# V's copies shared by two engines, M's second groups moved to another PSUM bank, and one reordered POOL step in the preparation of a fused cross-attention and FFN kernel

## What was changed

Six edits, all in the preparation:

- `warm` multiplies a new tile of zeros that DVE sets first (`warm_sb`) and no longer the identity that POOL builds; the counts go from 7 and 2 to 8 and 1.
- The transposed context is written in two tiles, T0 and H1; DVE copies the first half, ACT the second.
- M's groups 2 and 3 of batch element 0 are written in the two banks of S0 (`M0.23`), and no longer in T1 and H0, which V occupies before them; other results change tile accordingly.
- ACT copies V's odd heads (rows 64 to 127), DVE the even ones; PE waits for both before VW.
- DVE makes x's low part before its V copies, where it was after them.
- POOL normalizes both tiles of the first pair before w1's fourth piece is dequantized.

```diff
-    order = [("ctxT", "T0"), ("K0", "T1"), ("K1", "H0"), ("WQ0", "H1"), ("WQ1", "T0"), ("XT0", "S1"), ("V0", "T1"), ("V1", "H0"),
-             ("M0.0", "H1"), ("M0.1", "T0"), ("M0.2", "T1"), ("M0.3", "H0"), ("VW0.2", "H1"), ("VW0.0", "T0"), ("S0.0", "S0"), ("S0.1", "S1"),
-             ("VW0.1", "T1"), ("XT1", "S1"), ("M1.0", "H0"), ("M1.1", "H1"), ("PT0.0", "S0"), ("M1.2", "T0"), ("M1.3", "T1"), ("PT0.1", "S1"),
-             ("VW1.0", "H0"), ("AO0.0", "T0"), ("AO0.1", "T1"), ("S1.0", "S0"), ("S1.1", "S1"), ("HT0", "H0"), ("VW1.1", "T0"), ("VW1.2", "T1")]
+    order = [("ctxT0", "T0"), ("ctxT1", "H1"), ("K0", "T1"), ("K1", "H0"), ("WQ0", "H1"), ("WQ1", "T0"), ("XT0", "S1"), ("V0", "T1"), ("V1", "H0"),
+             ("M0.0", "H1"), ("M0.1", "T0"), ("M0.23", "S0"), ("VW0.2", "T1"), ("VW0.0", "H0"), ("S0.0", "S0"), ("S0.1", "S1"),
+             ("VW0.1", "T1"), ("XT1", "S1"), ("M1.0", "H1"), ("M1.1", "T0"), ("PT0.0", "S0"), ("M1.2", "H0"), ("M1.3", "T1"), ("PT0.1", "S1"),
+             ("VW1.0", "H1"), ("AO0.0", "T0"), ("AO0.1", "T1"), ("S1.0", "S0"), ("S1.1", "S1"), ("HT0", "H0"), ("VW1.1", "T0"), ("VW1.2", "T1")]
     for a in range(1, NA):
         if a > 1:
             order += [(f"S{a}.0", "S0"), (f"S{a}.1", "S1"), (f"F2.{a - 2}.1", "T1"), (f"HT{a - 1}", "S0")]
...
         ident = sb("ident", [P, P])
         neg_half = sb("neg_half", [P, NT])
+        warm_sb = sb("warm_sb", [P, P])
         table_probe = sb("table_probe", [P, 1])
         bn1, mv1 = sb("bn1", [P, NT, 6]), sb("mv1", [P, NT, 2])
...
         def m_heads(m, b, n):
             return m[:, b, n // 2, :, :].rearrange("p h (k e j) -> p (h k) e j", k=K // 2, e=2)[:, :, n % 2, :]
+
+        def m_home(b, n):
+            if b == 0 and n >= 2:
+                return "M0.23", (n - 2) * BANK
+            return f"M{b}.{n}", 0
+
         def f32(t):
             return t.bitcast(F32)
...
         bias_rows = [sem(f"bias_rows{b}") for b in range(B)]
         stored = sem("stored")
-        zeroed, ident_ready, vT_zeroed, probs_ready = sem("zeroed"), sem("ident_ready"), sem("vT_zeroed"), sem("probs_ready")
+        warm_ready, v_even_done, zeroed, ident_ready, vT_zeroed, probs_ready = sem("warm_ready"), sem("v_even_done"), sem("zeroed"), sem("ident_ready"), sem("vT_zeroed"), sem("probs_ready")
         half_ready, b2_done = sem("half_ready"), sem("b2_done")
         ctxT_done, kT_done, vT_done, wqT_done, neg_sum_done = sem("ctxT_done"), sem("kT_done"), sem("vT_done"), sem("wqT_done"), sem("neg_sum_done")
         bo_hi_done, bo_split = sem("bo_hi_done"), sem("bo_split")
...
                 pool.wait_ge(b2_in, 16)
                 nc.gpsimd.tensor_scalar(b2_half[:, :], b2_half[:, :], 0.5, None, ALU.mult).then_inc(b2_done, 1)
                 pool.wait_ge(s1_in, 16 * C)
-                for n in range(2 * C):
+                for n in range(2 * C - 1):
                     dequantize_w1(n)
                 normalize(0, 0)
                 normalize(0, 1)
+                dequantize_w1(2 * C - 1)
                 for n in range(2 * C):
                     lower_w1(n)
                 rsqrt1(1)
...
                     ins.then_inc(freed[place[f"WQ{n}"][0]], 1)
                 def m_hi_part(b, n):
-                    r = wait_filled(act, f"M{b}.{n}")
-                    nc.scalar.activation(m_heads(m_hi, b, n), r[:, 0:HALF].rearrange("p (k j) -> p k j", k=K), ACT.Copy,
+                    name, at = m_home(b, n)
+                    r = wait_filled(act, name)
+                    nc.scalar.activation(m_heads(m_hi, b, n), r[:, at:at + HALF].rearrange("p (k j) -> p k j", k=K), ACT.Copy,
                                          scale=DH ** -0.5 / D).then_inc(m_hi_done, 1)
                 def vw_hi_part(b, n):
                     r = wait_filled(act, f"VW{b}.{n}")
                     m0, m1 = b * JC + 2 * n, b * JC + min(2 * n + 2, JC)
                     nc.scalar.activation(flat(vw_hi[:, m0:m1, :]), r[:, 0:(m1 - m0) * D], ACT.Copy).then_inc(vw_hi_done, 1)
+
+                def place_v(n):
+
+                    name = f"V{n}"
+                    r = wait_filled(act, name)[:, 0:2 * BJ].rearrange("p (k b j) -> p k b j", k=2, b=B)
+                    two = slice(2 * n, 2 * n + 2)
+                    nc.scalar.activation(v_cols[DH:P, two, :, J:PAIR], r[DH:P, :, :, :], ACT.Copy).then_inc(freed[place[name][0]], 1)
                 def x_hi(a):
                     r = wait_filled(act, f"XT{a}")
...
                     act.wait_ge(w1_done, n + 1)
                     nc.scalar.activation(w1_hi[:, c, cols], w1_sb[:, c, cols], ACT.Copy).then_inc(w1_hi_done, 1)
+                r = wait_filled(act, "ctxT1")
+                nc.scalar.activation(ctxT[:, 1, :], r[0:CC, 0:BJ], ACT.Copy).then_inc(freed["H1"], 1)
                 place_k(0)
                 place_k(1)
                 center_wq(0)
                 center_wq(1)
                 x_hi(0)
+                act.wait_ge(vT_zeroed, 1)
+                place_v(0)
+                place_v(1)
                 for n in range(4):
                     m_hi_part(0, n)
                 act.wait_ge(bo_in, 16)
...
                     name = f"V{n}"
                     r = wait_filled(dve, name)[:, 0:2 * BJ].rearrange("p (k b j) -> p k b j", k=2, b=B)
                     two = slice(2 * n, 2 * n + 2)
-                    nc.vector.tensor_copy(v_cols[0:DH, two, :, 0:J], r[0:DH, :, :, :])
-                    nc.vector.tensor_copy(v_cols[DH:P, two, :, J:PAIR], r[DH:P, :, :, :]).then_inc(freed[place[name][0]], 1)
+                    nc.vector.tensor_copy(v_cols[0:DH, two, :, 0:J], r[0:DH, :, :, :]).then_inc(v_even_done, 1)
                 def sum_wq(n):
                     r = wait_filled(dve, f"WQ{n}")
...
                 def m_lo_part(b, n):
                     dve.wait_ge(m_hi_done, 4 * b + n + 1)
-                    bank = place[f"M{b}.{n}"][0]
-                    nc.vector.scalar_tensor_tensor(m_heads(m_lo, b, n), ps[bank][:, 0:HALF].rearrange("p (k j) -> p k j", k=K), DH ** -0.5 / D,
-                                                   f32(m_heads(m_hi, b, n)), ALU.mult, ALU.subtract).then_inc(freed[bank], 1)
+                    name, at = m_home(b, n)
+                    bank = place[name][0]
+                    ins = nc.vector.scalar_tensor_tensor(m_heads(m_lo, b, n), ps[bank][:, at:at + HALF].rearrange("p (k j) -> p k j", k=K), DH ** -0.5 / D,
+                                                         f32(m_heads(m_hi, b, n)), ALU.mult, ALU.subtract)
+                    if (b, n) != (0, 2):
+                        ins.then_inc(freed[bank], 1)
                 def vw_lo_part(b, n):
                     dve.wait_ge(vw_hi_done, vw_order.index((b, n)) + 1)
...
                     two = slice(2 * p, 2 * p + 2)
                     nc.vector.tensor_tensor(y_lo[:, two, :], y[:, two, :], f32(y_hi[:, two, :]), ALU.subtract).then_inc(y_lo_done, 1)
-                r = wait_filled(dve, "ctxT")
-                nc.vector.tensor_copy(ctxT[:, :, :], r[0:CC, 0:2 * BJ].rearrange("p (n j) -> p n j", n=2)).then_inc(freed["T0"], 1)
+                nc.vector.memset(warm_sb[:, :], 0.0).then_inc(warm_ready, 1)
+                r = wait_filled(dve, "ctxT0")
+                nc.vector.tensor_copy(ctxT[:, 0, :], r[0:CC, 0:BJ]).then_inc(freed["T0"], 1)
                 sum_wq(0)
                 sum_wq(1)
                 stats1(0)
                 dve.wait_ge(vT_zeroed, 1)
+                x_lo(0)
                 place_v(0)
                 place_v(1)
-                x_lo(0)
                 for n in range(4):
                     m_lo_part(0, n)
                 dve.wait_ge(bo_hi_done, 1)
...
                 def warm(n):
                     for _ in range(n):
-                        mm(ps["S1"][:, 0:P], ident[:, :], ident[:, :], start=True, stop=True)
+                        mm(ps["S1"][:, 0:P], warm_sb[:, :], warm_sb[:, :], start=True, stop=True)
                 def project(what, n, weight):
                     r = emptied(f"{what}{n}")
...
                 def make_m(b, c):
-                    names = [f"M{b}.{2 * c + e}" for e in range(2)]
-                    rs = [emptied(name) for name in names]
+                    homes = [m_home(b, 2 * c + e) for e in range(2)]
+                    rs = [emptied(name) for name, _ in homes]
                     ins = [None, None]
                     for k in range(K):
                         for e in range(2):
                             rows = slice(e * DH, (e + 1) * DH)
-                            ins[e] = mm(rs[e][:, k * J:(k + 1) * J], wqT[rows, k, c * P:(c + 1) * P], kT[rows, k, b, :], start=True, stop=True)
+                            ins[e] = mm(rs[e][:, homes[e][1] + k * J:homes[e][1] + (k + 1) * J], wqT[rows, k, c * P:(c + 1) * P], kT[rows, k, b, :], start=True, stop=True)
                     for e in range(2):
-                        fill(names[e], ins[e])
+                        if homes[e][0] != homes[1][0] or e == 1:
```

(19 more changed lines are left out.)

## The program it belongs to

```
x: 2 x 1024 x 256 (16 tiles of 128 tokens); ctx: 2 x 77 x 192; 8 heads of 64; F = 1024
h   = layernorm(x)
q   = h @ Wq ; k = ctx @ Wk ; v = ctx @ Wv
x   = x + softmax(q k^T / 8) v @ Wo + bo            (per head)
h   = layernorm(x) * gamma + beta
w1  = (fc1_q - 128) * fc1_scales ; w2 = (fc2_q - 128) * fc2_scales   (groups of 128 rows)
out = x + 0.5 * (silu(h @ w1 + b1) @ w2 + b2)
```

## Baseline

| what | value |
|---|---|
| time, median of 3 runs | 193.17 us (192.78 to 193.65) |
| profiled execution: its own time, its span | 193.64 us, 191.9 us |
| PE busy | 184.8 us (96% of the span) |
| DVE, ACT, POOL busy | 124.4, 121.7, 116.0 us |
| chain of work that ended last | PE 85%, DVE 12%, issue 1% |
| context's copy (L595) | at 5.41, 0.47 us |
| K projected, first group | starts at 6.11 us |
| M for batch element 0: first pair of groups, second pair | start at 12.52 and 14.03 us |
| V's four copies on DVE (L491, L492) | 11.94 to 13.88 us |
| first score matmul | starts at 16.75 us |
| fourth piece of w1 dequantized (L291) | ends at 23.41 us |
| first FC2 product, after w2's low part | starts at 50.6 us |

### One profiled run, no edit

One profiled execution on the slowest core, in us unless ns is written; L12 is line 12 of the kernel. 1 busy time (PEld: TensorE's weight loads), 2 busy tenths in 40 slices (PEclk: granted clock), 3 DMA queues, 4 the chain that ended last, 5 costly groups with the idle time before them and its releaser, 6 DMA issues.

```text
span 191.9 us, 3879 instructions
## 1 busy us (share of the span) xinstructions
PE 184.8 (96%) x1502; PEld 181.4 (95%) x1502; DVE 124.4 (65%) x262; ACT 121.7 (63%) x227; POOL 116.0 (60%) x159
## 2 busy tenths in 40 slices
PE   6999989989899999999999999999999999999994
PEld 6989879789899999999999999999999999999894
DVE  0097997999969464964496558846693668165441
ACT  3157790499918981898378935895289717952580
POOL 5031997459983977098708962597449663768020
PEclk9999999999999999999999999999999999999999
DMA  6995793000000100010001000100001000100101
GB/s 168 318 406 148 219 388 110 2 0 4 2 0 0 58 0 0 3 55 0 3 0 55 3 0 0 33 29 0 0 19 40 0 3 0 55 3 0 55 3 55
DMA packets 9480, 10.72 MB, mean 56 GB/s; under 512 B 2268, under 2 KB 8183, under 8 KB 9335
## 3 DMA queue, kind: packets, MB, share of 16 engines
q1 hardware_dynamic: 8837, 9.70, 15.2%
q10 hardware_dynamic: 626, 0.79, 1.5%
HBM read 8.38 MB, written 2.10 MB: 55 GB/s over the span
## 4 chain that ended last, share of the span: by engine, by line
PE 85%; DVE 12%; issue 1%; ACT 0%; POOL 0%; POOLq 0%
PE T L801 22%; PE H L789 20%; PE S L756 13%; PE T L777 13%; PE S L763 4%; PE S L710 3%; PE S L688 2%; DVE w_lo L587 2%; PE T L740 2%; DVE hT_lo L569 1%; DVE q_sb L581 1%; PE H L740 1%; PE T L729 1%; PE T L695 1%; DVE smax L520 1%
## 5 line engine op out<-in xcount | busy, mean ns | idle before, releaser
L286 POOL TENSOR_TENSOR y_lo<-y,y_hi 128x512 fp32r<-128x512 f32 x28 | 37.5, 1363 | 3.0 <-ACT y_hi L397 2.9
L254 POOL TENSOR_TENSOR probs<-probs,rsum 128x616 f32<-128x616 f32 x16 | 19.1, 1218 | 32.3 <-DVE rsum L539 32.3
L789 PE MATMUL H<-hT_hi,w_hi 128*128 128x256 f32 x128 | 37.2, 291 | 1.2 <-issue 0.8
L801 PE MATMUL T<-w_hi,y_hi 128*128 128x256 f32 x128 | 36.8, 288 | 0.5 <-DVE w_lo L587 0.5
L801 PE MATMUL T<-w_lo,y_hi 128*128 128x256 f32 x128 | 35.7, 279 | 0.0
L801 PE MATMUL T<-w_hi,y_lo 128*128 128x256 f32 x128 | 35.7, 279 | 0.0
L789 PE MATMUL H<-hT_hi,w_lo 128*128 128x256 f32 x128 | 35.7, 279 | 0.0
L789 PE MATMUL H<-hT_lo,w_hi 128*128 128x256 f32 x128 | 35.6, 278 | 0.0
L393 ACT ACTIVATE y<-H,vec 128x256 f32<-128x256 f32 x64 | 26.6, 468 | 8.3 <-PE H L789 8.3
L366 ACT ACTIVATE probs<-probs,rstd 128x616 f32<-128x616 f32 x16 | 12.9, 807 | 27.4 <-DVE probs L527 27.4
L789 PEld LDWEIGHTS H<-hT_hi,w_hi 128*128 128x128 f32 x128 | 24.1, 188 | 1.8 <-issue 1.2
(11 more groups left out here) (119 smaller groups left out, 461.3 us busy)
## 6 DMA issues: line engine op xcount, KB each, us to landing
q_sb<-in_L_ffn_fc_q SPq DMA_DIRECT2D x2, 1024.0 KB, 8.1
out_x<-x_sb SPq DMA_DIRECT2D x16, 128.0 KB, 1.8
x_sb<-in_x SPq DMA_DIRECT2D x7, 256.0 KB, 8.2
s_sb<-in_L_ffn_fc_scales SPq DMA_DIRECT2D x2, 512.0 KB, 11.4
s_sb<-in_L_ffn_fc_scales SPq DMA_DIRECT2D x1, 1024.0 KB, 7.8
wq_sb<-in_L_xattn_Wq SPq DMA_DIRECT2D x1, 512.0 KB, 5.7
wo_sb<-in_L_xattn_Wo SPq DMA_DIRECT2D x1, 512.0 KB, 8.2
wk_sb<-in_L_xattn_Wk ACTq DMA_DIRECT2D x1, 384.0 KB, 4.3
```

The lines of the kernel that those rows point to most:

```text
L254: nc.gpsimd.tensor_tensor(p, p, rsum[:, j, :].unsqueeze(2).to_broadcast([P, HEADS, J]), ALU.mult).then_inc(norm_done, 1)
L286: nc.gpsimd.tensor_tensor(y_lo[:, two, :], y[:, two, :], f32(y_hi[:, two, :]), ALU.subtract).then_inc(y_lo_done, 1)
L789: ins = mm(r[:, q * W:(q + 1) * W], wt[:, c, m * P:(m + 1) * P], ht[:, c, :], start=i == 0, stop=i == len(steps) - 1)
L801: ins = mm(o, yt[:, m, j * P:(j + 1) * P], wt[:, m, :], start=m == 0 and i == 0, stop=m == M - 1 and i == 2)
```

## Forecast, written ahead of the run

The prediction took the preparation's chain of small PE products and copies, with PE almost never idle afterwards, as the bound. It summed 0.35 + 0.5 + 0.2 = 1.05 us off 193.17, giving 192.1 us, range 191.4 to 192.9 us.

## Measured

New time over old: 0.9954, so close to no change.

| | before | changed |
|---|---|---|
| time, median | 192.95 us (192.74 to 193.65, 8 runs) | 192.27 us (192.01 to 192.48, 8 runs) |
| ratio | 1 | 0.9954, 95% interval 0.9941 to 0.9967 |
| profiled execution, its span | 191.9 us | 190.4 us |

The ratio is worth 0.89 us (0.0046 x 192.95), the medians differ by 0.68 us, and the two traces by 1.5 us. The trace of before is of the slowest of its eight runs (193.64 us), so its distances to the changed kernel's trace are larger than the measured gain. A ratio is not that of the two medians, and it leaves out executions more than 1.5% above the fastest of their kernel.

The account below looks back on a forecast made before the run.

Parts of the forecast that it names:

- a microsecond out of the preparation reaches the end: Preparation up to the first scores: one chain, with PE almost never idle afterwards, so time saved there should reach the end.
- The start: Start of PE: zeros from DVE, split context copy and shorter warm-up let K start 0.3 to 0.4 us sooner; counted 0.35 us.
- The clock: TensorE's clock at K's first group: may rise about 0.5 us sooner; start worth 0.5 us if so, 0.2 us if not.
- M's second pair and V's copies: M: second pair starts near 13.5 instead of 14.03 us in S0, V's copies shared with ACT; saves 0.5 us.
- GpSimd's order: First normalization on POOL: starts at 23.36 us, input ready at 23.11 us; one w1 piece moved behind it saves 0.2 us.
- The low parts of w1: Four low parts of w1: end where they did, near 30.8 us, just soon enough for the second layernorm on POOL.
- A gain of over 0.5%: Whole kernel: faster by over 0.5%, chance 0.53, against 0.41 for within 0.5% and 0.06 for slower.
- The way to no gain: Gap before K: clock rises later, K's second group and transposes take twice their time, costing about 1.5 us; 193.6 us.

## Afterwards

### Why the prediction was right in its direction and wrong in its parts

**The main cause.** The change makes the kernel 0.46% faster (ratio 0.9954, interval 0.9941 to 0.9967; 192.27 us) because GpSimd's first normalization, which PE waits for, starts sooner: at 21.78 us in the changed kernel's trace and 23.36 us before (1.58 us, more than the measured gain, since the trace before is of the slowest of eight executions). Two parts of the change do this together. The M and V edits make the scores, and so the normalization's input, ready sooner; taking one of w1's pieces out of GpSimd's way lets the normalization use it. With the M and V edits alone the kernel ran at a ratio of 1.0008 (0.9977 to 1.004): the input was ready at 22.27 us, and GpSimd was busy with w1 until 23.2 us. With GpSimd's new order as well, and TensorE's start and the context's copy still as before, the ratio was 0.9954 (0.9937 to 0.997). The kernel with everything but GpSimd's new order ran at 1.0042 (1.0015 to 1.0069). Nor does the new order bring the gain without the M and V edits whole: with M's second pair behind V again the ratio was 0.9994 (0.9973 to 1.0016), with V's copies all on VectorE 1.0008 (0.9982 to 1.0035).

**That a microsecond out of the preparation reaches the end: right.** In eight traces the stretch from the first transposes of the probabilities to the end was 167.1 to 167.6 us, while the transposes themselves began between 23.11 and 24.68 us.

**The start, counted as 0.35 us: wrong.** The forecast was that TensorE (PE) starts sooner on zeros from VectorE, that K, its first projection, follows 0.3 to 0.4 us sooner, and that this reaches the end. PE did start 0.47 us sooner (1.04 against 1.51 us), and K 0.35 us sooner. With only the start put back the kernel took 192.42 us, ratio 0.9954; with it as changed, 192.28 us, ratio 0.9956. If it is worth anything it is less than these runs resolve. The step left out was what the next steps wait for beside PE. V needs Wv, and in five of the eight traces PE waited for that transfer, which landed up to 8.9 us after its issue. Further on GpSimd needs the scales of w1: in both traces of the changed kernel they released it (at 18.08 and 18.33 us), and its three pieces ended 0.4 and 0.2 us after the normalization's input was ready, so a still sooner input would have won nothing there.

**The clock, counted as part of that: misread.** The forecast took the 2.02 us of K's first group beside 1.21 us for its twin as a cost that the kernel before has, and hoped to win a part of it back by letting the clock rise sooner. The traces of two other kernels with the old start, product for product, show 1.27 and 1.26 us. The 0.75 us were the chance of the traced execution, the slowest of its eight (193.64 us where the median is 192.95). They may well be most of the gap between the 1.5 us that the two traces differ by and the 0.7 to 0.9 us that was measured; that is an estimate, as the kernel before has one trace only. The Trainium skill, "TensorE: Matmul & The Clock Gate", section "What's actually happening", says that the number of products met by the lower clock varies from run to run of one kernel; this case's traces agree, with 2.02 us against 1.27 us in a kernel that starts alike.

**M's second pair and V's copies, counted as 0.5 us: the size was right, the worth was not its own.** The forecast was that the pair, in a bank of its own, no longer waits for V's copies, and that two engines have these done when VW begins. From V's first product to the first scores the traces show 6.42 us before and 5.84 and 5.94 us in the changed kernel, 0.5 to 0.6 us less. Both halves are needed: 6.27 us with the pair behind V again, 6.79 us with V's copies on VectorE. But without GpSimd's new order the time did not move.

**GpSimd's order, counted as 0.2 us: the term that was mis-sized, by a factor of about five.** It stands for the piece of w1 that goes behind the first normalization. The two kernels that differ in it alone, both with the M and V edits and the old start, are 0.0054 apart, 1.04 us (0.35 to 1.7 us by their intervals), and 0.96 us apart in their traces. The forecast priced it by the trace before, where the normalization started 0.25 us after its input, and supposed that GpSimd's pieces would move ahead with the scores. In that trace they could have: ScalarE's conversion of w1 released GpSimd at 18.40 us, and the scales had landed by 16.3 us. But in six of the seven other traces the last of the scales landed at 17.7 to 18.2 us, and with the M and V edits ScalarE is ready sooner (in the changed kernel it converts the first piece from 15.91 us on): the scales, and no longer ScalarE, released GpSimd at 18.08 us in the changed kernel and at 18.25 us in that with the M and V edits alone. Then the four pieces of 1.25 us each are the bound as soon as the scores come sooner. The low parts of w1, which now end at 30.40 us where they ended at 30.72 us, cost nothing that the traces show, as forecast.

So the total, 1.05 us forecast and 0.7 to 0.9 us measured, came near in part by luck: the start, which should have been about nothing, and GpSimd's order, which should have been near 1 us, were off in opposite directions, and the 0.5 us of the M and V edits came only together with that order. A gain of over 0.5%, which the forecast held the likeliest (0.53), is not established: the measured one is 0.46% (0.33 to 0.59%).

**The way to no gain, a gap that keeps the clock low: did not happen.** The forecast's way to 193.6 us was that the shorter warm-up leaves PE idle before K and so at the lower clock. PE was idle 0.41 and 0.21 us before K, and K's two groups took 1.29 and 1.21 us; in the trace of the kernel with everything but GpSimd's new order it was even idle 1.04 us right before K, and they took 1.32 and 1.21 us.

What stays open: the kernel with everything but GpSimd's new order took 194.51 us, 1 us more than the mechanism accounts for (ratio 1.0042, beside 1.0008 for the kernel with the old start too, with intervals that overlap). GpSimd's new order without any other edit was not run; by the trace before it would be worth at most 0.25 us, an estimate.

### What to carry to other kernels

- When an edit makes one input of a step come sooner, look up when the step's own engine is free and what holds it: here an engine whose work hung on a transfer turned a 0.25 us overlap into 1 us, and the edit that looked smallest decided whether the others counted.
- A number from one trace near the start of a kernel needs a second trace, or at least the place of the traced run among the timed ones, before it enters a sum.
- Before counting a sooner start, list what each of the next steps waits for beside its predecessor, transfers above all; a wait of zero in the profile does not say how near the transfer was.

### What the runs showed of the hardware

The weights' transfers do not land at a fixed time. Wk took 4.3 to 5.3 us from issue to landing, Wv 7.0 to 8.9 us, w1's scales 11.4 to 12.9 us (the middle of their two transfers), in eight executions of kernels that issue them in the same order. Late Wk and late Wv mostly came together. These are the lines of the view of the transfers, first of the changed kernel, then of the one with everything but GpSimd's new order:

```profile
s_sb<-in_L_ffn_fc_scales SPq DMA_DIRECT2D x2, 512.0 KB, 12.4
...
wk_sb<-in_L_xattn_Wk ACTq DMA_DIRECT2D x1, 384.0 KB, 4.6
wv_sb<-in_L_xattn_Wv SPq DMA_DIRECT2D x1, 384.0 KB, 7.4
```

```profile
s_sb<-in_L_ffn_fc_scales SPq DMA_DIRECT2D x2, 512.0 KB, 12.9
...
wk_sb<-in_L_xattn_Wk ACTq DMA_DIRECT2D x1, 384.0 KB, 5.3
wv_sb<-in_L_xattn_Wv SPq DMA_DIRECT2D x1, 384.0 KB, 8.9
```

The Trainium skill, "DMA: Bandwidth & Descriptors", section "Issuing engines are not separate DMA queues", says that transfers run on the same 16 engines and interleave, whichever engine issued them. The traces fit: Wk is issued by ScalarE's queue and Wv by SyncE's, both are late together in the second view, and from 6 to 12 us the transfer engines are busy throughout (a share of 1.06 to 1.09 in the traces read for that stretch).

The profile's clock row shows the full clock from the first slice on, also where K's first group took 2.02 us; only the products' durations tell the lower rate.

In the two kernels with the M and V edits and GpSimd's old order, five of twelve executions each had a mean granted clock of 0.98 to 0.99 and took 194.4 to 196.9 us; in all 94 executions of the other kernels timed beside them, the kernel before among them, it was 0.998 or more. In the trace of one of the two PE waited 1.34 us before the first transposes, the longest of the eight traces; in that of the other 0.70 us. Whether the wait is the reason was not tried. The medians of these two kernels rest in part on those executions; without them they are 193.25 us (M and V edits alone) and 194.27 us.
